# Decoder layer: attention scores of a quad in two 64-key column groups, with four small edits around it

## Chip, cores, metric

One core of one Trainium2 chip. The metric is the device time of one execution in microseconds; the median of three runs is given, and one further execution was profiled.

## What is computed

A pre-norm decoder layer on x of 4 x 1024 x 256 (batch, rows, width), all in fp32, in three residual steps:

```python
x = x + attn(layernorm(x))          # 16 heads of 16, hyperbolic distance in place of a dot product
x = x + xattn(layernorm(x), ctx)    # 16 heads of 64 over 77 context rows
x = x + ffn(layernorm(x))           # one of 8 experts per batch element, 256 -> 1024 -> 256, relu
```

The first attention's weights are softmax(-arccosh(1 + 2 |q-k|^2 / ((1-|q|^2)(1-|k|^2)))) over the 1024 keys. Where all norms are large (a flag computed on the chip), the kernel takes a short form: with features of 18 values per head, one matmul gives z for each pair of query and key, and the weight is linear in z and sqrt(z^2 - 1). The linear part is summed exactly through a small matrix Gm, the rest by weighing with the square root.

## The kernel before

**Batches.** The four batch elements ("batches" 0 to 3) run one after another. Each has three stages: the self-attention in 64 *quads*, the exchange attention over the context (in the code `x_...`) in 8 tiles of 128 rows, and the front of the next batch (norm, transposes, q/k/v, features, turns). The expert layer of batch b-1 is not a stage of its own: its matmuls stand beside the quads of batch b. That of batch 3 comes last.

**A quad.** A quad is four heads (a group g) x 128 keys (kt) x 512 queries (qh); kt runs fastest, so 8 quads share one accumulator, bank 6 of PSUM. `scores(q)` (L1301) does four matmuls, one per head j, from the 18 rows 32j to 32j+17 of kT and qT (a row group of the array each), with 128 keys as columns of the stationary operand, into four banks: 0, 1 and a pair that alternates (2, 3 or 4, 5). ScalarE squares bank 0 (L532), in every fourth quad banks 0 and 1 in one operation; otherwise VectorE moves bank 1 (L889) and squares it (L896). VectorE moves the pair (L891) and GpSimd squares it (L416). ScalarE then takes the root of all four (L540), two quads later. `weigh(q)` (L1316) multiplies the roots by v in four column groups of 32, and at kt = 0 puts the Gm term (L1312) ahead. Scores of quad q+1 wait for the square and the move of banks 0 and 1 of quad q.

**Order on TensorE** (written out by hand, `batch` of the TensorE block). For each q: `scores(q)`; then in batch 0 `weigh(q-4)`, and in the others two `weigh` at every even q; then `beside(q)`: in batches 1 to 3 at odd q two slots of the expert's hidden layer (`hidden_part`, L1242, four column groups of 32) or of its second layer (`y_part`, L1269). Slots 0 to 3 of the hidden layer stand beside quad 0, behind a wait for Gm. In batch 0 a Gm matmul run (L1224) stands there. At q = 45 and 47 output projections (L1329), at q = 53 and 55 (`TURN_AT`) transposes of the next norm (L1158) take the place, and ScalarE moves these out (L487).

**The jump.** Quad 0 stands ahead of a branch on the flag (`pe.If(fast == 0)`), all other quads behind it, in the Else part.

**Exchange attention.** Per tile t: `x_scores(t)` (L1388, four banks), VectorE's maximum and shift (L952, L957), ScalarE's exponential (L605), VectorE's sum, reciprocal and product (L964 to L968), `x_turn(t)` (L1411) with ScalarE's copies (L599), `x_weigh(t)` over ten pieces of the keys (L1425), VectorE's residual (L973). `x_scores(t)` waits for the shift of t-1. The weighing of tile 5 (T-3) is cut: its first four pieces stand ahead of the last scores (t = 7), the other six behind.

**Front.** VectorE makes the features (L710 to L721), then norm_low and one_minus_k (L725, L727). `front_turns` transposes 16 items (L1209) through four banks, so item n waits for the copy of item n-4, and a wait counts the copies of ScalarE (`turn_s`) and VectorE (`turn_v`) apart. ScalarE copies the even items (L513), VectorE the odd ones (L733).

DMA (SyncE's queue) brings the exchange matrices, x of the next batch and the expert's weights; none of it is touched.

Of the kernel before, what the change touches and what calls it, by code (L numbers as in the profile page):

```python
# [13 lines left out]
P = 128  # L14
# [5 lines left out]
def decoder_layer(nc, x, ctx_in, wq, wk, wv, wo, Wq, Wk, Wv, Wo, bo, Wr, br, W1, b1, W2, b2, out):  # L20
# [27 lines left out]
    with ctx:  # L48
# [132 lines left out]
        def x_piece(t, i):  # L181
            return PS[:, (4, 5, 7 if t else 4)[i], :]

        def x_place(t):
            return PS[:, 3 if t == T - 2 else 6, 0:C]
# [11 lines left out]
        def hidden_place(f):  # L197
            return PS[:, 6 if f == 1 else 7, :]
# [22 lines left out]
        def second_by_scalar(q):  # L221
            return q % 4 == 3

        def by_vector(q):
# [6 lines left out]
            nlow=1, nlowT=1, flag=1, scaled=2,  # L231
            turned=4 * G, turn_s=2 * G, turn_v=2 * G, gmat=G, g_ready=G,
            scored=QUADS, squared=QUADS, z_second=by_vector(QUADS), z_pair=QUADS, z_sq_pair=QUADS,
# [42 lines left out]
        def turn_place(n):  # L276
            return PS[:, (6, 7, 2, 3)[n % 4], :]

        def after_turned(eng, n, b):
            after(eng, "turn_s", (n + 1) // 2, b)  # L280
            if n >= 2:
                after(eng, "turn_v", n // 2, b)

# [158 lines left out]
        def _(act):  # L442
# [67 lines left out]
            def front_turned(b):  # L510
                for n, (w, g, half) in list(enumerate(TURNS))[0::2]:
                    after(act, "turned", n + 1, b)
                    act.activation((qT, kT)[w][:, g, half * 512:(half + 1) * 512], turn_place(n), ACT.Copy  # L513
                                   ).then_inc(sem["turn_s"], 1)
# [146 lines left out]
        def _(dve):  # L661
# [68 lines left out]
            def front_turned(b, half):  # L730
                for n, (w, g, _) in list(enumerate(TURNS))[half * 2 * G + 1:(half + 1) * 2 * G:2]:
                    after(dve, "turned", n + 1, b)
                    dve.tensor_copy((qT, kT)[w][:, g, half * 512:(half + 1) * 512], turn_place(n)  # L733
                                    ).then_inc(sem["turn_v"], 1)
# [339 lines left out]
        def _(pe):  # L1074
# [173 lines left out]
            def hidden_beside(b, s):  # L1248
                if s % 2 == 0:
                    f = s // 2  # L1250
                    if f == 0:
                        after(pe, "b1_out", 1, b)
                    elif f == 2:
                        after(pe, "h_act", 1, b)
                        after(pe, "h_dve", 1, b)
                    elif f > 2:
                        after(pe, "h_act" if f % 2 else "h_dve", (f + 1) // 2, b)
                hidden_part(b, s, hidden_place(s // 2), 4)

# [23 lines left out]
            def batch(b):  # L1283
                def scores(q):
# [15 lines left out]
                    for j, bank in ((0, 0), (1, 1), (2, pair_bank(q)), (3, pair_bank(q) + 1)):  # L1300
                        mm = pe.matmul(PS[:, bank, :], kT[j * S:j * S + NF, g, kt * P:(kt + 1) * P],  # L1301
                                       qT[j * S:j * S + NF, g, qh * QW:(qh + 1) * QW], start=True, stop=True)
                    mm.then_inc(sem["scored"], 1)
# [187 lines left out]
                for t in range(3, T):  # L1491
                    if t == TH:
                        after(pe, "xt", TH, b)
                    x_scores(t, range(3))
                    if t < T - 1:
                        x_turn(t - 1, range(1))
                    x_scores(t, range(3, 4))
                    if t == T - 1:
                        x_weigh(t - 2, range(4, PT))
                    x_turn(t - 1, range(3) if t == T - 1 else range(1, 3))  # L1500
                    x_weigh(t - 1, range(4) if t == T - 2 else range(PT))
                after(pe, "shifted", T, b)
# [80 lines left out]
```

## Time and profile before

| | |
|---|---|
| median of 3 runs | 1398.29 us (1398.21 to 1398.56) |
| the profiled execution | 1400.48 us |
| its span, first to last instruction | 1398.6 us |
| TensorE busy (PE), weight loads (PEld) | 1345.8, 682.8 us |
| VectorE, ScalarE, GpSimd busy | 1029.0, 864.0, 617.8 us |
| mean granted TensorE clock | 0.991 |

All times of rows come from the profiled execution and count from its first instruction. An fp32 matmul stands there as two passes, each with a weight load (PEld); passes on different tiles of the array (`18*128` is 18 rows by 128 columns) overlap. A timeline line merges neighbours of one source line: its length reaches to the end of the last. `[0.50 <-X]` is idle time before the line and what ended it.

### The profile page before, as it was taken

The page shows a single profiled execution, that of the slowest core. Times are in us where ns is not written, and L with a number is a line of the kernel's source. Part 1 is how long each engine was busy: PE and PEld are TensorE (multiplying, and loading weights), DVE is VectorE, ACT ScalarE, POOL GpSimd, SP SyncE. Part 2 cuts the span into 40 slices and gives each one's busy share as a digit, 9 for nine tenths or more (in the row PEclk, how much of TensorE's full clock was granted, in tenths as well). Part 3 has the DMA queues.
Part 4 walks back from the last instruction along what each step waited for, and adds up shares of the span by engine and source line. Part 5 has one row for each costly group of instructions (what it writes and reads, how often), then busy time and mean ns, then how long its engine had stood idle before and what let it go on. Part 6 is the DMA issues. An engine that isn't in the chain of part 4 may idle for free.

```text
span 1398.6 us, 23927 instructions
## 1 busy us (share of the span) xinstructions
PE 1345.8 (96%) x9744; PEld 682.8 (49%) x9744; DVE 1029.0 (74%) x1576; ACT 864.0 (62%) x900; POOL 617.8 (44%) x334
## 2 busy tenths in 40 slices
PE   7999999899999999999999999999999999999979
PEld 5672222487732233377652233368772233358737
DVE  1568999778758888777867878877868788967721
ACT  4539998633458888832448888842438888853310
POOL 1118898400148778600128867810107876930010
PEclk9999999999999999999999999999999999999989
DMA  6830000000300000010030000010040000000010
GB/s 172 270 124 1 2 1 1 2 0 1 128 12 1 2 1 16 2 46 1 6 133 1 1 2 16 2 47 0 1 138 2 1 1 16 1 17 1 1 64 30
DMA packets 38554, 44.24 MB, mean 32 GB/s; under 512 B 5633, under 2 KB 35545, under 8 KB 38425
## 3 DMA queue, kind: packets, MB, share of 16 engines
q1 hardware_dynamic: 38425, 42.48, 9.3%
q8 instruction: 86, 1.41, 0.4%
q14 instruction: 43, 0.35, 0.1%
HBM read 28.18 MB, written 14.29 MB: 30 GB/s over the span
## 4 chain that ended last, share of the span: by engine, by line
PE 84%; ACT 5%; issue 5%; DVE 4%; POOL 2%; DMA 0%; ACTq 0%; SPq 0%; DVEq 0%
PE PS L1301 16%; PE PS L1316 13%; PE PS L1388 10%; PE PS L1425 10%; PE PS L1269 8%; PE PS L1242 8%; PE PS L1180 4%; PE PS L1411 2%; PE PS L1312 2%; ACT arena_t L532 2%; PE PS L1329 2%; PE PS L1224 2%; ACT arena_t L540 2%; PE PS L1209 1%; PE PS L1095 1%
## 5 line engine op out<-in xcount | busy, mean ns | idle before, releaser
L416 POOL TENSOR_TENSOR arena_t<-arena_t 128x1024 f32<-128x1024 f32 x256 | 556.3, 2177 | 306.1 <-DVE arena_t L891 303.5
L540 ACT ACTIVATE arena_t<-arena_t 128x2048 f32<-128x2048 f32 x256 | 487.9, 1909 | 1.3 <-POOL arena_t L416 0.6
L891 DVE TENSOR_SCALAR arena_t<-PS 128x1024 f32<-128x1024 f32 x256 | 311.0, 1215 | 18.7 <-PE PS L1301 18.6
L1301 PE MATMUL PS<-kq 18*128 18x512 f32 x2048 | 292.6, 640 | 22.5 <-ACT arena_t L532 12.6
L532 ACT ACTIVATE arena_t<-PS 128x512 f32<-128x512 f32 (+1 forms) x256 | 181.0, 707 | 133.7 <-PE PS L1301 129.6
L1316 PE MATMUL PS<-arena_t,v_aug 128*32 128x512 f32 x2048 | 253.5, 599 | 2.8 <-ACT arena_t L540 2.8
L889 DVE TENSOR_SCALAR arena_t<-PS 128x512 f32<-128x512 f32 x192 | 131.8, 686 | 95.6 <-PE PS L1301 94.3
L1301 PEld LDWEIGHTS PS<-kq 18*128 18x128 f32 x2048 | 80.7, 183 | 210.6 <-issue 117.5
L392 POOL MEMSET arena_a<- 128x3328 f32 (+1 forms) x8 | 14.7, 1834 | 306.1 <-PE PS L1425 253.3
L1425 PE MATMUL PS<-arena_m,arena_a 128*128 128x256 f32 (+1 forms) x640 | 144.8, 380 | 0.4
L1388 PE MATMUL PS<-arena_m,x_xT 128*128 128x308 f32 x512 | 141.4, 424 | 2.5 <-DVE arena_t L957 2.5
L599 ACT ACTIVATE arena_a<-PS 128x512 f32<-128x512 f32 (+1 forms) x96 | 46.1, 524 | 153.8 <-PE PS L1411 153.6
L1316 PEld LDWEIGHTS PS<-arena_t,v_aug 128*32 128x32 f32 x2048 | 54.2, 109 | 171.4 <-issue 122.6
L896 DVE TENSOR_TENSOR arena_t<-arena_t 128x512 f32<-128x512 f32 x192 | 134.2, 699 | 0.0
L1242 PE MATMUL PS<-x_xT,arena_w 128*32 128x512 f32 (+1 forms) x832 | 124.9, 609 | 3.9 <-DMA arena_w<-in_L_ffn_W_dram 3.9
L1425 PEld LDWEIGHTS PS<-arena_m,arena_a 128*128 128x128 f32 (+1 forms) x640 | 119.0, 190 | 17.3 <-ACT arena_a L599 1.9
L1269 PE MATMUL PS<-arena_w,arena_a 128*32 128x256 f32 (+1 forms) x1664 | 121.6, 381 | 0.0
L1388 PEld LDWEIGHTS PS<-arena_m,x_xT 128*128 128x128 f32 x512 | 95.2, 190 | 36.4 <-DVE arena_t L957 4.1
L1269 PEld LDWEIGHTS PS<-arena_w,arena_a 128*32 128x32 f32 (+1 forms) x1664 | 69.7, 116 | 66.7 <-issue 37.7
L605 ACT ACTIVATE arena_t<-arena_t 128x1232 f32<-128x1232 f32 x32 | 39.4, 1231 | 61.9 <-DVE arena_t L957 61.8
L1242 PEld LDWEIGHTS PS<-x_xT,arena_w 128*32 128x32 f32 (+1 forms) x832 | 33.4, 117 | 85.9 <-issue 77.3
L964 DVE TENSOR_REDUCE psumr<-arena_t 128x16 f32<-128x1232 f32 x32 | 45.7, 1428 | 31.4 <-ACT arena_t L605 31.4
(118 smaller groups left out, 1240.8 us busy)
## 6 DMA issues: line engine op xcount, KB each, us to landing
arena_m<-m_cols_dram SPq DMA_DIRECT2D x4, 1232.0 KB
arena_m<-n_rows_dram SPq DMA_DIRECT2D x4, 1152.0 KB
arena_w<-in_L_ffn_W_dram SPq DMA_DIRECT2D x4, 1024.0 KB, 8.9
arena_w<-in_L_ffn_W_dram SPq DMA_DIRECT2D x4, 896.0 KB, 5.1
m_cols_dram<-kq SPq DMA_DIRECT2D x4, 616.0 KB, 6.3
n_rows_dram<-kq SPq DMA_DIRECT2D x8, 308.0 KB
m_cols_dram<-arena_t SPq DMA_DIRECT2D x4, 616.0 KB, 6.6
n_rows_dram<-arena_t SPq DMA_DIRECT2D x8, 308.0 KB
```

The source lines that it names most:

```text
L416: pool.tensor_tensor(zt, zt, zt, ALU.mult).then_inc(sem["z_sq_pair"], 1)
L532: act.activation(root[:, q % NBUF, 0:n * QW], PS[:, 0:n, :].rearrange("p j q -> p (j q)"), ACT.Square, bias=1.0).then_inc(sem["squared"], 1)
L540: act.activation(root[:, q % NBUF, :], root[:, q % NBUF, :], ACT.Sqrt, bias=-1.0).then_inc(sem["rooted"], 1)
L889: dve.tensor_scalar(z_second, PS[:, 1, :], 0.0, 1.0, ALU.max, ALU.add).then_inc(sem["z_second"], 1)
L891: dve.tensor_scalar(root[:, q % NBUF, 2 * QW:4 * QW], PS[:, pair_bank(q):pair_bank(q) + 2, :].rearrange("p j q -> p (j q)"), 0.0, 1.0, ALU ...
L896: dve.tensor_tensor(z_second, z_second, z_second, ALU.mult).then_inc(sem["z_sq_second"], 1)
L1242: mm = pe.matmul(bank[j * n:(j + 1) * n, :], W1_sb[:, c, ft * P + j * n:ft * P + (j + 1) * n], xT[:, c, half * 512:(half + 1) * 512], star ...
L1269: last = pe.matmul(place[j * n:(j + 1) * n, :], hT[:, f, t * P + j * n:t * P + (j + 1) * n], W2_sb[:, f, :], start=(f == 0), stop=(f == FT ...
L1301: mm = pe.matmul(PS[:, bank, :], kT[j * S:j * S + NF, g, kt * P:(kt + 1) * P], qT[j * S:j * S + NF, g, qh * QW:(qh + 1) * QW], start=True, ...
L1316: mm = pe.matmul(acc[j * S:(j + 1) * S, :], v_aug[:, kt, 4 * g + j, :], root[:, q % NBUF, j * QW:(j + 1) * QW], start=False, stop=(kt == T ...
L1388: last = pe.matmul(PS[:, i, 0:4 * NK], xT[:, c, t * P:(t + 1) * P], Mb[:, c, 4 * i * NK:4 * (i + 1) * NK], start=(c == 0), stop=(c == CT - 1))
L1425: last = pe.matmul(x_place(t), pT[0:n, t % 2, k, :], Nb[0:n, k, :], start=(k == 0), stop=(k == PT - 1))
```

## The change

Five edits. Scores of every quad but the first are done in two column groups of 64 keys. Slots 0 to 3 of the hidden layer, beside quad 0, are done in one column group of 128 in place of four of 32. Item 1 of the turns is copied by ScalarE. Quad 55 is no longer one of those whose second tile ScalarE squares. The weighing of tile 5 in the exchange attention has six pieces ahead of the last scores in place of four.

```diff
+        AHEAD = 6
...
         def second_by_scalar(q):
-            return q % 4 == 3
+            return q % 4 == 3 and q not in TURN_AT
...
-            turned=4 * G, turn_s=2 * G, turn_v=2 * G, gmat=G, g_ready=G,
+            turned=4 * G, turn_s=2 * G + 1, turn_v=2 * G - 1, gmat=G, g_ready=G,
...
+        def turned_by_scalar(n):
+            return n == 1 or n % 2 == 0
+
         def after_turned(eng, n, b):
-            after(eng, "turn_s", (n + 1) // 2, b)
-            if n >= 2:
-                after(eng, "turn_v", n // 2, b)
+            by_scalar = sum(turned_by_scalar(i) for i in range(n))
+            after(eng, "turn_s", by_scalar, b)
+            if n > by_scalar:
+                after(eng, "turn_v", n - by_scalar, b)
...
             def front_turned(b):
-                for n, (w, g, half) in list(enumerate(TURNS))[0::2]:
+                for n, (w, g, half) in enumerate(TURNS):
+                    if not turned_by_scalar(n):
+                        continue
...
-                for n, (w, g, _) in list(enumerate(TURNS))[half * 2 * G + 1:(half + 1) * 2 * G:2]:
+                for n, (w, g, _) in list(enumerate(TURNS))[half * 2 * G:(half + 1) * 2 * G]:
+                    if turned_by_scalar(n):
+                        continue
...
-                hidden_part(b, s, hidden_place(s // 2), 4)
+                hidden_part(b, s, hidden_place(s // 2), 4 if s >= len(hidden_slots(0)) else 1)
...
-                        mm = pe.matmul(PS[:, bank, :], kT[j * S:j * S + NF, g, kt * P:(kt + 1) * P],
-                                       qT[j * S:j * S + NF, g, qh * QW:(qh + 1) * QW], start=True, stop=True)
+                        n = P // 2 if q else P
+                        for keys in range(0, P, n):
+                            mm = pe.matmul(PS[keys:keys + n, bank, :],
+                                           kT[j * S:j * S + NF, g, kt * P + keys:kt * P + keys + n],
+                                           qT[j * S:j * S + NF, g, qh * QW:(qh + 1) * QW], start=True, stop=True,
+                                           skip_group_check=n < P)
...
                     if t == T - 1:
-                        x_weigh(t - 2, range(4, PT))
+                        x_weigh(t - 2, range(AHEAD, PT))
                     x_turn(t - 1, range(3) if t == T - 1 else range(1, 3))
-                    x_weigh(t - 1, range(4) if t == T - 2 else range(PT))
+                    x_weigh(t - 1, range(AHEAD) if t == T - 2 else range(PT))
```

## Rows read from the trace of the kernel before

**Rows 1.** The page: busy time, and the chain that ended last, by engine.
```profile
PE 1345.8 (96%) x9744; PEld 682.8 (49%) x9744; DVE 1029.0 (74%) x1576; ACT 864.0 (62%) x900; POOL 617.8 (44%) x334
...
PE 84%; ACT 5%; issue 5%; DVE 4%; POOL 2%; DMA 0%; ACTq 0%; SPq 0%; DVEq 0%
```

**Rows 2.** Windows; columns: stretch, length, busy of PE, PEld, DVE, ACT, POOL, clock.
```profile
112.00:250.00 138.00, 126.25 (x952) 31.53 (x952) 129.18 (x169) 132.89 (x113) 121.24 (x59) 1.00 0.01 1
...
415.00:480.00 65.00, 65.00 (x540) 16.45 (x540) 53.20 (x69) 56.85 (x50) 53.62 (x30) 1.00 0.01 1
```

**Rows 3.** Timeline of TensorE, batch 1; columns: start, length, engine, line.
```profile
420.87 1.14 PE L1301 MATMUL PS<-kq 18*128 18x512 f32 x8
...
421.94 1.92 PE L1242 MATMUL PS<-x_xT,arena_w 128*32 128x512 f32 x16
...
423.79 1.14 PE L1301 MATMUL PS<-kq 18*128 18x512 f32 x8
```

**Rows 4.** Timeline of the weight loads of the same hidden run.
```profile
421.94 0.16 PEld L1242 LDWEIGHTS PS<-x_xT,arena_w 128*32 128x32 f32 x8 [0.76 <-issue]
...
422.39 0.13 PEld L1242 LDWEIGHTS PS<-x_xT,arena_w 128*32 128x32 f32 x4 [0.30 <-issue]
...
422.82 0.13 PEld L1242 LDWEIGHTS PS<-x_xT,arena_w 128*32 128x32 f32 x4 [0.30 <-issue]
```

**Rows 5.** Groups by line and form: the weight loads of weighing.
```profile
L1316 PEld LDWEIGHTS PS<-arena_t,v_aug 128*32 128x32 f32 x2048 | 54.2, 109 | 171.4 <-issue 122.6 <-ACT arena_t L540 46.7
```

**Rows 6.** Timeline of TensorE around the jump behind quad 0, batches 0 to 3.
```profile
92.49 2.05 PE L1224 MATMUL PS<-v_aug,arena_a 128*128 128x128 f32 x16
...
96.53 1.55 PE L1301 MATMUL PS<-kq 18*128 18x512 f32 x8 [1.99 <-issue]
...
390.97 3.64 PE L1242 MATMUL PS<-x_xT,arena_w 128*32 128x512 f32 x32
...
395.99 1.14 PE L1301 MATMUL PS<-kq 18*128 18x512 f32 x8 [1.37 <-issue]
...
405.38 1.14 PE L1301 MATMUL PS<-kq 18*128 18x512 f32 x8 [0.38 <-ACT arena_t L532]
...
723.21 1.14 PE L1301 MATMUL PS<-kq 18*128 18x512 f32 x8 [1.13 <-issue]
...
730.70 1.14 PE L1301 MATMUL PS<-kq 18*128 18x512 f32 x8 [0.37 <-ACT arena_t L532]
...
1048.41 1.14 PE L1301 MATMUL PS<-kq 18*128 18x512 f32 x8 [1.01 <-issue]
```

**Rows 7.** Windows behind the jump of batch 1, same columns as rows 2.
```profile
398.00:399.00 1.00, 1.00 (x8) 0.31 (x5) 1.00 (x2) 0.00 (x0) 0.00 (x0) 0.50 0.00 0
```

**Rows 8.** Timeline of the front of batch 0, turns: PE, DVE and ACT.
```profile
81.75 2.35 PE L1209 MATMUL PS<-ident,arena_a 128*128 128x128 f32 x20
...
82.47 0.60 ACT L513 ACTIVATE kq<-PS 128x512 f32<-128x512 f32 x1
...
83.26 0.60 ACT L513 ACTIVATE kq<-PS 128x512 f32<-128x512 f32 x1 [0.19 <-PE PS L1209]
...
83.77 1.28 DVE L733 COPY kq<-PS 128x512 f32<-128x512 f32 x2
...
84.59 1.50 PE L1209 MATMUL PS<-ident,arena_a 128*128 128x128 f32 x12 [0.50 <-DVE kq L733]
```

**Rows 9.** Timeline of batch 1 at quads 55 and 56.
```profile
561.22 1.03 ACT L532 ACTIVATE arena_t<-PS 128x1024 f32<-128x1024 f32 x1
...
562.31 1.14 PE L1301 MATMUL PS<-kq 18*128 18x512 f32 x8 [0.69 <-ACT arena_t L532]
```

**Rows 10.** Timeline of batch 1, end of the exchange attention.
```profile
658.54 4.42 PE L1388 MATMUL PS<-arena_m,x_xT 128*128 128x308 f32 x16 [0.62 <-DVE arena_t L957]
...
662.90 0.75 DVE L670 BATCH_NORM_STATS2 stats<-x 128x6 f32<-128x256 f32 x2
...
663.68 1.44 DVE L952 TENSOR_REDUCE pmax<-PS 128x16 f32<-128x1232 f32 x1
```

## The prediction

> **What bounds the kernel now.** I read the page first. TensorE is busy 96% of the span and holds 84% of the chain that ended last [rows 1], so a microsecond saved on TensorE counts wherever nothing else ends last. Next the windows by stage: from quad 7 to 28 of batch 1 PE is busy 65.00 of 65 us, with ScalarE at 56.85, VectorE at 53.20 and GpSimd at 53.62, while in batch 0, which has no expert layer to do beside its quads, PE has 126.25 of 138 and ScalarE 132.89 [rows 2]. So batches 1 to 3 run at PE's pace and batch 0 at ScalarE's.
>
> The timeline of one PE-bound quad gives the anatomy: scores at 420.87, two slots of hidden work at 421.94, the next scores at 423.79. That is 1.07 + 1.85 = 2.92 us [rows 3]. An fp32 matmul runs as two passes (x8 for four calls). In the hidden work, passes of four 32-column tiles follow each other by 0.43 (422.39 to 422.82), but the first takes 0.45 (421.94 to 422.39) [rows 4]: loading 32 columns shows for some 0.02 to 0.03. Four passes end at 421.94 + 0.45 + 3 x 0.43 = 423.68, and the next scores start at 423.79: 0.11 is lost where the shape of the tiles changes. So scores are 2 x 0.43 of streaming, 0.11 for the change of shape behind them, and 0.10 to 0.11 for the first load of 128 columns, four times that of 32 columns.
>
> **Part 1, scores on two column groups.** A quad behind the first has 8 score calls of 64 columns in place of 4 of 128: 16 passes for 8, 252 times. If all eight tiles stream together, streaming is unchanged, and the exposed first load halves, 0.107 to 0.053. Against that stand four more tiles to start: four loads of 109 ns take 0.13 together [rows 4, 5], so a further tile starts 7 ns later, and the last of eight ends 4 x 7 = 27 ns later. Net 0.027 per quad. The Trainium skill (TensorE: Matmul & The Clock Gate, "The mechanism") has neighbouring tiles start about 4 ns apart. By that figure the net would be 0.037 and this term 6.9 us; the trace's 7 ns decides.
>
> No row shows a 64-column tile on 18 rows. Bounds: 0.053 a quad if the extra tiles start for nothing; for the other side see the rivals. I take 0.027, made of the two rows nearest to it. Of 189 such quads in batches 1 to 3 some three wait for ScalarE (behind the jump and at the two turns), so 186 x 0.027 = **5.0 us** (0 to 9.9). ScalarE, the next engine, has 8 of 65 us free [rows 2], so it takes nothing back. In batch 0 the square ends last, which covers nearly all; only around each new accumulator, where PE has four more matmuls, does the gain get through: **0.5 us** (0 to 2).
>
> **Part 2, long passes at the jump.** The four hidden slots beside quad 0 go from 32 passes (64 instructions with their loads) to 8 passes of 128 columns (16 instructions). Behind them comes the branch into the quads. In batch 0, where 16 passes stand ahead of it, the first scores behind it start 96.53 - 92.49 = 4.04 after the run began; in batch 1, with 32 passes, 395.99 - 390.97 = 5.02, with PE idle for 1.37; in batches 2 and 3 the idle is 1.13 and 1.01 [rows 6], so 4.78 and 4.66. I read this as: the branch takes its time whatever PE does, and is reached later when more instructions are ahead of it. With 8 passes it should be reached no later than in batch 0: at least 0.98 + 0.74 + 0.62 = 2.3 saved. At most all the idle goes, 3.5, less the longer first load (0.08 each): 3.3. I take the middle, **2.8 us**. The long run itself lasts 3.6 us as before, since eight passes stream as long as eight groups of four. Batch 0 has no hidden work, and its idle of 1.99 stays [rows 6].
>
> The granted clock was 0.50 from 398 on, after the 1.37 idle of batch 1 [rows 7], the 1.2 GHz level. From quad 1 to quad 4 it took 405.38 - 395.99 = 9.39 us, in batch 2 730.70 - 723.21 = 7.49, so the fall cost 1.9 [rows 6]. Without the idle I expect no fall there: 1.9 us in an execution that had it.
>
> **Part 3, the copies at the turns** (front_turned). Item 1 goes from VectorE to ScalarE. VectorE takes it at 83.77, behind L718 to L727, and PE waits: 20 transposes from 81.75, the next at 84.59, idle 0.50 [rows 8]. Pitch is (2.35 - 1.50) / 8 = 0.106, so the 20 were through at 83.88 and PE slipped by 0.7. ScalarE has item 0 at 82.47 and item 2 only at 83.26 [rows 8], so item 1 is out by 83.7 and item 2 by 84.2; VectorE starts item 3 at 83.77 and is in time for item 7. Four fronts show the same gap: 4 x 0.65 = **2.6 us** (0 to 2.8). What would be late next is item 4 on ScalarE (84.7), wanted at 85.2.
>
> **Part 4, quad 55.** Its second square leaves ScalarE, so its L532 does one tile in place of the two at 1.03, some 0.4 less, and VectorE gets two operations more. Scores of quad 56 sat 0.69 for ScalarE in batch 1 [rows 9]. They would then start when VectorE's second tile is out, some 0.3 earlier, but VectorE comes over a microsecond later to quad 56's tiles, so quad 57 may wait instead. Zero there (-0.3 to +0.3 each); in batch 0, where ScalarE ends last, **0.4 us**.
>
> **Part 5, last exchange scores (AHEAD = 6).** PE waits 0.62 before the last scores for VectorE's shift [rows 10]. Two more pieces of L1425 (0.43 each) fill that, and the last scores start 0.07 late. But in batches 0 to 2 VectorE first does statistics and begins the shift of tile 7 at 663.68, though the scores were out by 662.9 [rows 10], and PE's next turns wait for that chain. So the fill is worth nothing, and costs nothing but 0.07 in batch 3. Zero; nothing is queued behind a new wait, as the second piece of the copy has long landed. No DMA moves.
>
> **Sum:** 5.0 + 0.5 + 2.8 + 2.6 + 0.4 = 11.3 us, and 1.9 more in an execution with the fallen clock. The profiled execution took 1400.48 (span 1398.6), so for it 1387.3. The median of the runs shown is 1398.29, 2.19 less than the profiled one; that is about the price of the one clock fall, so I assume that the timed runs lack it, and subtract 11.3: **1387.0 us**.
>
> **Rivals.**
> *A, slower: the two tiles of one row group do not stream together.* The pair for one head reads the same 18 rows of q. If the second tile waited for the first, each pass would double: 0.86 more per quad, less the 0.03. Batches 1 to 3: 189 x 0.83 = 157 us. Batch 0: PE would need 1.90 + 0.96 = 2.86 against the 2.44 of now (138 us over 113/2 quads, two ScalarE operations each [rows 2]), 26 more. With the other parts' 6.3 gained, 1575 us. It decides from 1.10 us a score group on. Against it: L1242's four tiles share all 128 rows and one moving operand and still follow at 0.43 a pass [rows 4]. For it: those are of one shape, with full rows. The skill's same section has a load overlap running matmuls only where its row group differs. Here the trace disagrees, as the loads at 422.39 [rows 4] fall into running matmuls of the same rows. A milder form, four tiles at a time, would cost about half: 1480. Chance 0.08 together.
> *B, the split is worth nothing or a little less:* loads of one row group go one after another, so the first pass again waits for 2 x 0.053, and the last tile ends 14 ns later. Batches 1 to 3: +2.6 instead of -5.0, so 1394.6; with the split at zero 1392. Against it: 0.45 for a first pass of four tiles on the same rows [rows 4]. Chance 0.15.
> *C, the jump stays as long:* the branch cannot start before the wait for Gm ahead of the hidden work, or the fetch behind it takes longer with 32 instructions a group. 1389.8, inside the range. Chance 0.15.
> *D, extra tiles free and all idle gone:* 5.0 + 0.5 more, and the clock fall if the timed runs had it: 1379.6 to 1381.5. Chance 0.15.
>
> **Numbers.** The forecast holds 0.47, A 0.08, B 0.15, C 0.15, D 0.15. The range leaves out A and the edges of B and D: 1379.5 to 1393.5. A measurement of this kernel can tell 0.2% (2.8 us) from no change. Faster: all but A and a third of B, 0.87; within 0.2%: 0.05; slower: 0.08.
>
> **What would show it.** After: scores-to-next-run 1.04 in place of 1.07, with x16; quads of batches 1 to 3 at 2.90; batch 0's length nearly as before; idle behind quad 0 under 0.5; no 0.50 gap in the L1209 transposes; the 0.62 gone, and as much idle again at the last turn. Wrong would be a score group over 1.10, or a fall of the clock in batches 1 to 3.

## The result, and the profile after

The changed kernel takes 1402.88 us (median of 20 runs, 1393.68 to 1408.94), the kernel before took 1398.42 in its 20 runs beside it. The ratio is 1.0027, 95% interval 1.0016 to 1.0038: slower, where 1387.0 was forecast, and outside the range. The profiled execution took 1399.10 (span 1397.3), one of the shorter ones.

The page, busy time and chain of the kernel after [before: rows 1], and then two windows by stage, whose columns are those of [rows 2]:

```profile
PE 1342.6 (96%) x11688; PEld 668.2 (48%) x11688; DVE 1037.3 (74%) x1580; ACT 865.1 (62%) x904; POOL 620.4 (44%) x334
...
PE 80%; POOL 6%; DVE 5%; issue 4%; ACT 4%; DMA 1%; ACTq 0%; SPq 0%; POOLq 0%; DVEq 0%
```

```profile
112.00:250.00 138.00, 125.56 (x1368) 26.93 (x1360) 129.58 (x170) 131.08 (x111) 121.60 (x59) 0.98 0.01 2
415.00:480.00 65.00, 65.00 (x720) 14.66 (x712) 53.52 (x69) 56.71 (x48) 53.11 (x31) 1.00 0.01 1
...
559.80:563.20 3.40, 3.40 (x28) 0.59 (x16) 3.40 (x4) 3.30 (x4) 2.75 (x2) 0.50 0.00 0
```

PE's busy time fell by 3.2 us and the middle of batch 1 is as full as before. What is new stands in the chain and in the clock: GpSimd's share of the chain went from 2% to 6%, PE's from 84% to 80%, and the granted clock is at 0.50, the 1.2 GHz level, for 3.4 us in the middle of batch 1, at 559.8. There are such falls in batches 2 and 3 as well (884.1 and 1215.2), and one of 6.8 us in batch 0, at 242.4. Before there was none near quad 55 in any batch.

Four parts look as forecast. One quad of batch 1, and the jump behind quad 0 of that batch, in the timeline of PE (columns: start, length, engine, line, operation):

```profile
392.02 3.70 PE L1253 MATMUL PS<-x_xT,arena_w 128*128 128x512 f32 x8
395.65 1.11 PE L1314 MATMUL PS<-kq 18*64 18x512 f32 x16
...
418.49 1.11 PE L1314 MATMUL PS<-kq 18*64 18x512 f32 x16
419.54 1.92 PE L1253 MATMUL PS<-x_xT,arena_w 128*32 128x512 f32 x16
421.39 1.11 PE L1314 MATMUL PS<-kq 18*64 18x512 f32 x16
```

The scores have sixteen passes and the next run starts 1.05 behind them, against 1.07 [rows 3]; the quad takes 2.90, against 2.92 there (2.93 on average). Behind the long run of eight passes the scores follow with no idle: from the start of the run it is 3.63 us, against 5.02 [rows 6], and the fall of the clock behind it [rows 7] is gone. The first turns of batch 0, and then the end of the exchange attention of batch 1:

```profile
82.90 2.78 PE L1220 MATMUL PS<-ident,arena_a 128*128 128x128 f32 x24
```

```profile
656.98 4.34 PE L1403 MATMUL PS<-arena_m,x_xT 128*128 128x308 f32 x16
661.15 1.89 PE L1440 MATMUL PS<-arena_m,arena_a 128*128 128x256 f32 x8
662.88 1.25 PE L1426 MATMUL PS<-ident,arena_t 128*128 128x128 f32 x10
665.10 3.26 PE L1440 MATMUL PS<-arena_m,arena_a 128*128 128x256 f32 x14 [0.96 <-DVE arena_t L968]
```

The gap of 0.50 between the 20th and the 21st transpose [rows 8] is closed, and the 0.62 in front of the last exchange scores [rows 10] too; but behind them PE now sits 0.96 for VectorE.

The fifth part does not. Batch 1 at quads 55 and 56, all engines; the row of 560.34 is from the timeline of GpSimd alone:

```profile
556.85 1.68 DVE L907 TENSOR_TENSOR arena_t<-arena_t 128x512 f32<-128x512 f32 x1
...
558.45 0.68 DVE L900 TENSOR_SCALAR arena_t<-PS 128x512 f32<-128x512 f32 x1
559.05 1.21 DVE L902 TENSOR_SCALAR arena_t<-PS 128x1024 f32<-128x1024 f32 x1
...
559.23 1.51 PE L1314 MATMUL PS<-kq 18*64 18x512 f32 x16 [1.08 <-ACT arena_t L541]
...
560.18 0.68 DVE L907 TENSOR_TENSOR arena_t<-arena_t 128x512 f32<-128x512 f32 x1
...
560.34 2.27 POOL L423 TENSOR_TENSOR arena_t<-arena_t 128x1024 f32<-128x1024 f32 x1
...
560.68 3.17 PE L1331 MATMUL PS<-arena_t,v_aug 128*32 128x512 f32 x16
560.78 2.11 DVE L795 TENSOR_TENSOR pair_rows<-rows_of,recip_den 128x256 f32<-128x256 f32 x1
...
562.82 0.68 DVE L900 TENSOR_SCALAR arena_t<-PS 128x512 f32<-128x512 f32 x1
...
563.78 1.11 PE L1314 MATMUL PS<-kq 18*64 18x512 f32 x16
```

Read it in order. VectorE's square of quad 54's second tile (L907, 556.85) takes 1.68 where this operation mostly takes 0.68: it runs beside a square of GpSimd that lasts from 556.09 to 557.98. So VectorE moves quad 55's second tile only at 558.45 (L900). Before the change ScalarE squared that tile straight away; now the scores of quad 56 wait for the move, which ends 0.10 ahead of them, and PE idles for 1.08. (The row names ScalarE, but its square of quad 55 was through at 558.42.)

Then VectorE squares quad 55's second tile itself (L907, 560.18). Its share of the attention rows (L795), which it does in every eighth quad, quad 55 among them, comes behind that, at 560.78. By then GpSimd has begun its square of quad 55's pair (560.34). The share takes 0.41 to 0.99 us in all other quads; here it takes 2.11 and ends at 562.89, 0.28 behind GpSimd's square. Only then does VectorE take up quad 56's tiles (562.82).

The scores of quad 57 start at 563.78, 4.55 behind those of quad 56. In this batch the share is not alone in that: the clock is down from 559.8 on, before the share begins, and PE's own weighing (L1331, 560.68) takes 3.17 in place of 1.92, until 563.85. Elsewhere each cause is seen alone. In batch 1 of e3 (below) the granted clock is 1.00 throughout quad 56, the share stands in the same way, and PE sits idle for 1.39 until VectorE has moved quad 56's tile (L900); the quad takes 4.36 there:

```profile
563.04 1.92 PE L1331 MATMUL PS<-arena_t,v_aug 128*32 128x512 f32 x16
...
563.54 2.11 DVE L795 TENSOR_TENSOR pair_rows<-rows_of,recip_den 128x256 f32<-128x256 f32 x1
...
565.57 0.68 DVE L900 TENSOR_SCALAR arena_t<-PS 128x512 f32<-128x512 f32 x1
...
566.35 1.12 PE L1314 MATMUL PS<-kq 18*64 18x512 f32 x16 [1.39 <-issue]
```

(`issue` stands where the profile names no wait; the move ends 0.10 before these scores start.)

Over the whole run the share has these shortest, middle and longest times (in ns), first after and then in the kernel without the reassignment (e1 below):

```profile
L795 DVE TENSOR_TENSOR pair_rows<-rows_of,recip_den x32: 414/514/2112, 136.7 to 1243.7; 128x256 f32<-128x256 f32 x32
```

```profile
L795 DVE TENSOR_TENSOR pair_rows<-rows_of,recip_den x32: 415/510/1025, 135.8 to 1233.9; 128x256 f32<-128x256 f32 x32
```

The 2.11 stands once in each batch after, in quad 55, and in no other quad.

### The profile page after: what moved, and what is told of

Its sections match the earlier page's. It is cut to its first block, busy times and chain, and to the rows that moved or that the text cites. A ratio compares the mean times of both kernels' runs of the same rounds, so it can differ in the third digit from the quotient of the medians.

```text
span 1397.3 us, 27815 instructions
## 1 busy us (share of the span) xinstructions
PE 1342.6 (96%) x11688; PEld 668.2 (48%) x11688; DVE 1037.3 (74%) x1580; ACT 865.1 (62%) x904; POOL 620.4 (44%) x334
## 3 DMA queue, kind: packets, MB, share of 16 engines
q8 instruction: 101, 1.65, 0.5%
## 4 chain that ended last, share of the span: by engine, by line
PE 80%; POOL 6%; DVE 5%; issue 4%; ACT 4%; DMA 1%; ACTq 0%; SPq 0%; POOLq 0%; DVEq 0%
PE PS L1314 14%; PE PS L1331 12%; PE PS L1440 10%; PE PS L1403 9%; PE PS L1253 8%; PE PS L1280 8%; POOL arena_t L423 4%; PE PS L1191 4%; PE PS L1426 2%; PE PS L1235 2%; PE PS L1327 2%; PE PS L1220 2%; PE PS L1200 2%; ACT arena_t L541 2%; POOL arena_w L415 2%
## 5 line engine op out<-in xcount | busy, mean ns | idle before, releaser
L902 DVE TENSOR_SCALAR arena_t<-PS 128x1024 f32<-128x1024 f32 x256 | 311.2, 1216 | 17.3 <-PE PS L1314 17.3
L1314 PE MATMUL PS<-kq 18*64 18x512 f32 (+1 forms) x4064 | 288.0, 618 | 23.5 <-ACT arena_t L541 17.8
L1331 PE MATMUL PS<-arena_t,v_aug 128*32 128x512 f32 x2048 | 257.2, 607 | 2.8 <-ACT arena_t L549 2.8
L900 DVE TENSOR_SCALAR arena_t<-PS 128x512 f32<-128x512 f32 x196 | 134.5, 686 | 89.2 <-PE PS L1314 88.1
L1314 PEld LDWEIGHTS PS<-kq 18*64 18x64 f32 (+1 forms) x4064 | 61.2, 131 | 212.8 <-issue 120.9
L1331 PEld LDWEIGHTS PS<-arena_t,v_aug 128*32 128x32 f32 x2048 | 54.6, 110 | 180.6 <-issue 119.5
L907 DVE TENSOR_TENSOR arena_t<-arena_t 128x512 f32<-128x512 f32 x196 | 138.7, 707 | 0.0
```

What stands on the lines that cost most here:

```text
L900: dve.tensor_scalar(z_second, PS[:, 1, :], 0.0, 1.0, ALU.max, ALU.add).then_inc(sem["z_second"], 1)
L902: dve.tensor_scalar(root[:, q % NBUF, 2 * QW:4 * QW], PS[:, pair_bank(q):pair_bank(q) + 2, :].rearrange("p j q -> p (j q)"), 0.0, 1.0, ALU ...
L907: dve.tensor_tensor(z_second, z_second, z_second, ALU.mult).then_inc(sem["z_sq_second"], 1)
L1314: mm = pe.matmul(PS[keys:keys + n, bank, :], kT[j * S:j * S + NF, g, kt * P + keys:kt * P + keys + n], qT[j * S:j * S + NF, g, qh * QW:(qh ...
L1331: mm = pe.matmul(acc[j * S:(j + 1) * S, :], v_aug[:, kt, 4 * g + j, :], root[:, q % NBUF, j * QW:(j + 1) * QW], start=False, stop=(kt == T ...
```

## The experiments

All ratios are to the kernel before, run on the same chip in the same job. "Quads 55 and 56" are the times from their scores to the next.

**1. Which part costs it.** e1 is the changed kernel with quad 55's second square given back to ScalarE; e2 is the kernel before with that one edit alone.

```diff
-            return q % 4 == 3 and q not in TURN_AT
+            return q % 4 == 3
```

> The changed kernel with quad 55 given back: ScalarE squares two tiles there as before. Theory 1 (quad 55's second tile puts VectorE behind GpSimd's run of squares, PE then idles over 1 us before quad 56 and the clock falls, 2.0 us a batch and more): 1388 to 1392, quads 55 and 56 back at 2.4 and 2.9 us, no clock fall there. Theory 2 (AHEAD gathers the idle of the last exchange scores at the last turns and the clock falls there in other executions): still over 1396. Theory 3 (the split costs by its instructions): unchanged, 1400 or more.

> The kernel before with quad 55's second square on VectorE and nothing else. Theory 1: slower than before, 1402 to 1410 against 1398.4, with a clock fall at quad 56 in most batches. Theories 2 and 3: within 2 us of before.

e1: 1387.84 (1386.80 to 1393.27), ratio 0.9936 [0.992, 0.9951], 10.5 below the 1398.3 of before. e2: 1409.52, ratio 1.0078 [1.0065, 1.0091]. The one edit costs 11 us alone and, between e1 and the changed kernel, 15.0 by the medians (12.7 by the ratios). The other four together give 10.5 by the medians, where 10.9 were forecast. One thing expected of e2 did not come: the clock fell in batch 0 alone (for 13.7 us, from 243.6), at quad 56 of no later batch, and quad 56 took 4.36 in each of those with the clock at full speed. The same place in e1:

```profile
555.62 1.03 ACT L541 ACTIVATE arena_t<-PS 128x1024 f32<-128x1024 f32 x1
556.27 1.21 DVE L902 TENSOR_SCALAR arena_t<-PS 128x1024 f32<-128x1024 f32 x1
...
556.71 1.12 PE L1314 MATMUL PS<-kq 18*64 18x512 f32 x16 [0.74 <-ACT arena_t L541]
557.41 0.97 DVE L795 TENSOR_TENSOR pair_rows<-rows_of,recip_den 128x256 f32<-128x256 f32 x1
...
559.61 1.11 PE L1314 MATMUL PS<-kq 18*64 18x512 f32 x16
```

VectorE has two operations fewer and goes from the pair (L902) straight to the share, which is over before GpSimd starts this quad's square. Quads 55 and 56 take 2.44 and 2.90, against 2.77 and 4.55 after.

**2. The other parts, with and without that edit.** e3 (AHEAD back to 4) and e4 (scores in one column group again) undo one part of the changed kernel. e5 to e8 do so in the kernel of e1: the split, the long passes, the copies at the turns, AHEAD. The edits in turn are AHEAD (e3, e8), the split (e4, e5), the passes (e6) and the copies (e7):

```diff
-        AHEAD = 6
+        AHEAD = 4
...
-                        n = P // 2 if q else P
+                        n = P
...
-                hidden_part(b, s, hidden_place(s // 2), 4 if s >= len(hidden_slots(0)) else 1)
+                hidden_part(b, s, hidden_place(s // 2), 4)
...
-            turned=4 * G, turn_s=2 * G + 1, turn_v=2 * G - 1, gmat=G, g_ready=G,
+            turned=4 * G, turn_s=2 * G, turn_v=2 * G, gmat=G, g_ready=G,
...
-            return n == 1 or n % 2 == 0
+            return n % 2 == 0
```

> The changed kernel with four pieces ahead of the last exchange scores as before. Theory 2: 1394 to 1398, the 0.62 idle is back before the last scores and the 0.96 before the last turns gone. Theories 1 and 3: within 2 us of the changed kernel's 1402.9.

> The changed kernel with all scores in one column group of 128 keys. If the split is worth its 0.03 us a quad (theory 1): 5 to 7 us slower than the changed kernel, 1408. Theory 3 (the doubled instructions cost at the jump or in fetching): as fast as the changed kernel or faster, 1402 or less, and the idle behind quad 0 of batch 0 back at 2.0 from 2.5.

> The changed kernel without the quad 55 edit and without the split, against 1387.8 with the split. Split worth its 0.027 a quad: 5.5 us slower, 1393.3. Split worth nothing by itself, as the comparison with quad 55's edit in place had it: 1388.

> The changed kernel without the quad 55 edit and with short passes beside quad 0. Long passes worth the branch reached earlier: 2.8 to 3.3 us slower plus a clock fall now and then, 1391 to 1393, idle behind quad 0 back at 1.0 to 1.4. Rival, the branch waits for Gm anyway: 1388.

> The changed kernel without the quad 55 edit and with item 1 of the turns on VectorE. Worth 0.65 in each of four fronts: 1390.4. Rival, batch 0 is bound by the stores ahead of the front and ScalarE behind it, so only three fronts count: 1389.8.

> The changed kernel without the quad 55 edit and with four pieces ahead of the last exchange scores. My sum has the edit at zero: 1387 to 1389. Rival, the idle gathered behind the last scores lets the clock fall there: 1385 to 1386, faster than 1387.8.

| kernel | median us | ratio | 95% interval |
|---|---|---|---|
| e3 | 1403.34 | 1.0038 | 1.0022 to 1.0054 |
| e4 | 1402.49 | 1.0028 | 1.0014 to 1.0041 |
| e5, e1 without the split | 1391.92 | 0.9947 | 0.9928 to 0.9965 |
| e6, e1 with short passes | 1393.28 | 0.9948 | 0.9931 to 0.9966 |
| e7, e1 without the move of the copy | 1391.94 | 0.9942 | 0.9925 to 0.996 |
| e8, e1 with AHEAD = 4 | 1389.45 | 0.9925 | 0.9909 to 0.9941 |

The medians put the split, the long passes and the copies at 4.1 to 5.4 us each, but the intervals of e5 to e8 overlap that of e1, so the sizes are taken from the traces. Quad 0 to quad 63 of a batch takes 189.13 us in batches 1 and 2 of e1 and 190.49 and 190.48 in e5: the split gives 1.36 in each. In batch 3 it is 190.80 and 190.48: a stall in e1 (part 6) takes the gain back. Quad 0 takes 4.70 in all three in e1 and 5.60, 5.97 and 5.87 in e6: 3.3 for the long passes. From quad 63 to quad 0 of the next batch e7's turns wait again; by the same stretch after against before (132.15, 132.99, 132.99 against 132.84, 133.70, 133.69) the move gives 0.7 each, as it does between e1 and e7 (132.99 against 133.68 in batches 1 and 2). e8 against e1 and e3 against after show nothing for AHEAD. e4 and the changed kernel are equal in time, where 5 to 7 us between them were expected. The traces say why. With both edits VectorE's square of quad 54 takes 1.68, and PE idles for 1.08 before quad 56; in e2, which like e4 has no split, that square takes 0.88, and PE idles for 0.46 in both. There GpSimd's square is 1.56 us old when VectorE's begins, in the changed kernel 0.76. So quad 55 takes 2.19 in e4 and 2.77 with the split, and the clock does not fall in batches 1 to 3 of e4 as it does in those of the changed kernel. While quad 55's edit is in, what the split saves is lost there, and an undo of one part in the changed kernel shows less than the same undo in e1.

In e3 one sees what the wait does in batch 0, where PE has no expert layer to do beside the quads. First the timeline at quad 57, then two windows:

```profile
238.52 2.11 DVE L795 TENSOR_TENSOR pair_rows<-rows_of,recip_den 128x256 f32<-128x256 f32 x1
...
241.33 1.12 PE L1314 MATMUL PS<-kq 18*64 18x512 f32 x16 [1.65 <-ACT arena_t L541]
```

```profile
236.00:243.00 7.00, 5.35 (x68) 1.38 (x60) 6.89 (x9) 6.33 (x7) 6.94 (x5) 1.00 0.00 0
243.00:256.00 13.00, 12.41 (x83) 2.02 (x80) 9.25 (x12) 9.32 (x8) 8.26 (x5) 0.50 0.00 1
```

PE sat idle for 1.65 us, and 1.8 us later the clock was at 0.50 and stayed there for 13.7 us. Batch 0 takes 171.76 us from quad 0 to quad 63 in e3, 171.60 in e4, 171.19 in e2, and 164.34 in e1: 7 us are lost in this one batch. The profiled execution of the changed kernel had half of that fall (6.8 us, 166.93), which fits its lying below its median.

**3. Is GpSimd late because of its norm tiles?** Just before quad 55 GpSimd also does four norm tiles (L415). The theory was that they put its squares behind. e9 is the changed kernel and e10 is e1, both with those four tiles left out (the normalised x of the first half is then not written).

```diff
-                    pool.tensor_scalar(x_hat[:, t, :], X[b % 2][:, t, :], meanvar[:, 0, t, 0:1], rstd[:, 0, t, :],
-                                       ALU.subtract, ALU.mult).then_inc(sem["xhat1"], 1)
+                    pool.sem_inc(sem["xhat1"], 1)
```

> The changed kernel, quad 55's edit in it, with GpSimd's four norm tiles beside quads 49 to 52 left out (they are not computed, only reported as done). Theory 1a (VectorE's share of the sums and its squares of quads 54 and 55 stand until GpSimd's running square ends, and GpSimd runs its squares without a gap there because the norm tiles have put it behind): no operation of VectorE over 1.3 us at quads 54 to 56, quads 55 and 56 at 2.1 to 2.4 and 2.9, and within 1 us of the twin that has quad 55 given back. Rival 1b (two more operations are simply too much for VectorE at the turns, whatever GpSimd does): still 2 us a batch slower than the twin, quad 56 over 4 us.

> The twin of the last: norm tiles left out too (not computed), quad 55 given back to ScalarE. Both theories: 1384 to 1388; the wait of 0.7 ahead of quad 56's scores for ScalarE stays.

e9: 1395.99, ratio 0.9987 [0.9975, 1.0]; e10: 1387.48, ratio 0.9928 [0.9912, 0.9944]. With GpSimd no longer behind, the edit still costs 8.5 us between the two, and the share still stands:

```profile
558.35 0.68 DVE L906 TENSOR_TENSOR arena_t<-arena_t 128x512 f32<-128x512 f32 x1
...
558.51 2.27 POOL L422 TENSOR_TENSOR arena_t<-arena_t 128x1024 f32<-128x1024 f32 x1 [0.32 <-DVE arena_t L901]
558.94 2.12 DVE L794 TENSOR_TENSOR pair_rows<-rows_of,recip_den 128x256 f32<-128x256 f32 x1
...
560.99 0.68 DVE L899 TENSOR_SCALAR arena_t<-PS 128x512 f32<-128x512 f32 x1
...
561.76 1.12 PE L1313 MATMUL PS<-kq 18*64 18x512 f32 x16 [1.39 <-issue]
```

That half of the theory fell. GpSimd waited for VectorE here ([0.32 <-DVE]), began the moment the pair was out, and the share came 0.43 behind. The scores of quad 57 start 0.10 behind VectorE's move of quad 56's tile (L899), at full clock. Quads 55 and 56 take 2.02 and 4.36, so the share alone costs 1.46 in quad 56, of which quad 55 gives 0.42 back. The norm tiles only change how much is lost: with them quad 54's square stands too.

**4. The order on VectorE, and the quad.** e13 keeps the edit and puts quad 55's share ahead of its square. e14 gives VectorE quad 51 (no share) in place of quad 55, e15 quad 47 (a share, no turn of x; the second edit with 47 for 51).

```diff
+                        if q == TURN_AT[1]:
+                            share(i)
                         if not second_by_scalar(q):
...
-                            elif at == 4:
+                            elif at == 4 and q != TURN_AT[1]:
```

```diff
-            return q % 4 == 3 and q not in TURN_AT
+            return q % 4 == 3 and q != 51
```

> The changed kernel, where VectorE does quad 55's share ahead of its square of the second tile. Theory (the square put the share behind the start of GpSimd's square, and the share then stood until that ended): the share takes 0.6 to 1.0 us where it took 2.11, quads 55 and 56 together take 5.2 to 5.8 us where they took 7.32, and the time is 1386 to 1391 us. The square may now stand until GpSimd's ends, as it comes later: if it does, 1390 to 1397 us. Rival (one square more on VectorE is the cost, wherever it stands): 1398 to 1404 us, with the quads at 7 us and over.

> The changed kernel, where quad 51 and not quad 55 has its second tile on VectorE; quad 51 has no share of the attention rows. Theory (the share behind the square is what costs): no period above 3.2 us around quad 51, and 1387 to 1390 us, as without the reassignment. Rival b (a third square in a row on VectorE costs it, in whatever quad): a period of 4 us and over behind quad 51 and 1398 to 1404 us.

> The changed kernel, where quad 47 and not quad 55 has its second tile on VectorE; quad 47 has a share and lies at no turn of x. Theory: VectorE's share in quad 47 stands for 2.0 to 2.3 us, a quad behind it takes over 4 us, and the time is 1396 to 1404 us. Rival c (quad 55 alone, by the transposes of x beside it): no period above 3.2 us there, and 1387 to 1390 us.

e13: 1403.04 (1400.35 to 1407.08), ratio 1.0023 [1.0008, 1.0038]. No gain at all; I had given 1397 as the worst if the square stood instead. In batch 1:

```profile
564.88 0.41 DVE L795 TENSOR_TENSOR pair_rows<-rows_of,recip_den 128x256 f32<-128x256 f32 x1
...
565.21 2.38 DVE L910 TENSOR_TENSOR arena_t<-arena_t 128x512 f32<-128x512 f32 x1
...
568.26 0.27 PEld L1316 LDWEIGHTS PS<-kq 18*64 18x64 f32 x16 [2.27 <-issue]
```

The share has its own 0.41, and the square behind it takes 2.38 in place of 0.68. Whichever of the two comes second stands; quad 56 takes 4.37, at full clock. Order alone does not help, since GpSimd starts as soon as the pair is out and only one of the two gets in ahead.

e15: 1405.74, ratio 1.004 [1.0025, 1.0055], some 2 us above the range I had given. The share of quad 47 stands in the same way, and the turn of x has no part in it:

```profile
541.79 0.68 DVE L907 TENSOR_TENSOR arena_t<-arena_t 128x512 f32<-128x512 f32 x1
542.39 2.11 DVE L795 TENSOR_TENSOR pair_rows<-rows_of,recip_den 128x256 f32<-128x256 f32 x1
...
546.96 0.17 PEld L1314 LDWEIGHTS PS<-kq 18*64 18x64 f32 x3 [3.27 <-issue]
```

e14: 1395.67 (1391.10 to 1397.96), ratio 0.9969 [0.9956, 0.9982], 7.8 above e1 by the medians and 4.6 by the ratios, and above the 1387 to 1390 expected. In batches 1 and 2 it is nearly as the theory had it: 189.53 us against e1's 189.13, so 0.4 a batch, where quad 55 costs 1.98 and quad 47 2.33 (191.11 and 191.46). (Quad 52 takes 4.16, over the 3.2 of the expectation, but it takes 3.76 in e1 too.) But batch 0 takes 174.29, 10 us more than e1's, and the theory had no word for that:

```profile
231.51 1.89 POOL L423 TENSOR_TENSOR arena_t<-arena_t 128x1024 f32<-128x1024 f32 x1
232.09 1.86 DVE L907 TENSOR_TENSOR arena_t<-arena_t 128x512 f32<-128x512 f32 x1
...
234.63 1.94 PE L1327 MATMUL PS<-kq,Gm 128*32 128x512 f32 x8 [2.37 <-DVE rows_of L786]
```

There a GpSimd square that was late (behind a norm tile) began before VectorE's own square, which then stood; PE sat 2.37 idle, and the clock was down for 10.2 us from 233.4. So it is not the share as such: VectorE's squares, which read SBUF twice as the share does, stand as well when they start while a GpSimd square runs.

**5. Take the GpSimd square away.** In e16, the changed kernel, and e17, the kernel of e1, GpSimd squares 16 of the 1,024 columns of quad 55's pair; the rest of it stays unsquared.

```diff
-                        pool.tensor_tensor(zt, zt, zt, ALU.mult).then_inc(sem["z_sq_pair"], 1)
+                        n = 16 if q == TURN_AT[1] else 2 * QW
+                        pool.tensor_tensor(zt[:, 0:n], zt[:, 0:n], zt[:, 0:n], ALU.mult).then_inc(sem["z_sq_pair"], 1)
```

> The changed kernel, where GpSimd's square of the third and fourth tiles of quad 55 covers 16 of 1,024 columns (the rest stays unsquared, in each batch). Theory (the share stands for GpSimd's square): the share of quad 55 takes 0.4 to 1.0 us where it took 2.11, quads 55 and 56 together take at most 5.8 us where they took 7.32, and the time is 1386 to 1392 us. Rival (VectorE's own queue is late in quad 55, with GpSimd or without): quad 56 still takes over 4 us, and the time stays at 1398 to 1404 us. Between them, if the share stands for GpSimd's square of quad 54 that still runs: 1392 to 1398 us.

> Its twin without the reassignment of quad 55, the same 16 columns. Theory: within 3 us of the kernel above, 1385 to 1389 us, with quads 55 and 56 at 5.0 to 5.4 us together. Rival: 9 to 15 us below the kernel above.

e16: 1395.83 (1394.86 to 1401.27), ratio 0.9983 [0.997, 0.9995]; e17: 1389.35, ratio 0.9937 [0.992, 0.9954]. In batch 1 of e16:

```profile
566.64 0.68 DVE L908 TENSOR_TENSOR arena_t<-arena_t 128x512 f32<-128x512 f32 x1
567.24 0.43 DVE L796 TENSOR_TENSOR pair_rows<-rows_of,recip_den 128x256 f32<-128x256 f32 x1
```

With both operations still on VectorE the share is back at 0.43, and quads 55 and 56 take 2.77 and 2.90 in batches 1 and 3. VectorE's own queue is no cause of the long quad 56, then; GpSimd's square is. In batch 2 the clock fell at 888.6, and quad 56 took 4.54 though the share took 0.43: the fall alone costs about as much as the share alone. In batch 0 the share falls on another quad's square (242.43, 2.11 again) and the clock falls for 13.7 us, batch 0 being 171.64 long against 164.46 in e17. With batches 2 and 3 that makes the 6.5 us between the twins: the third case of the expectation, not the first.

Put side by side, batch 1 of each kernel, in us; the last column counts the falls of the clock in quad 56 or 57 in batches 1 to 3:

| kernel | idle before quad 56 | quad 55 | quad 56 | falls |
|---|---|---|---|---|
| before | 0.69 | 2.42 | 2.92 | 0 |
| e1, without quad 55's edit | 0.74 | 2.44 | 2.90 | 0 |
| e2 and e4, no split | 0.46 | 2.19 | 4.36 | 0 |
| e9, no norm tiles | 0.31 | 2.02 | 4.36 | 1 |
| e3 | 1.08 | 2.78 | 4.36 | 2 |
| e13, share first | 1.08 | 2.78 | 4.37 | 1 |
| e16, short pair square | 1.06 | 2.77 | 2.90 | 1 |
| after | 1.08 | 2.77 | 4.55 | 3 |

So three things lie in the loss against e1: 0.34 in quad 55, where the scores of quad 56 wait for VectorE behind quad 54's square; 1.46 in quad 56, where the share stands; and a fall of the clock, about 1.6 where it comes by itself. In the changed kernel the fall lies over the share's stand in batches 1 and 2 (1.98 together), and behind it in batch 3 (3.7, of which a longer stall of part 6 makes 0.3).

**6. A stall behind the branch.** In e1, batch 3, the first quad behind the branch takes 4.57 and not 2.90, in the midst of hidden work; PE waits for nothing:

```profile
1038.74 1.05 PE L1253 MATMUL PS<-x_xT,arena_w 128*32 128x512 f32 x5
1040.43 1.91 PE L1253 MATMUL PS<-x_xT,arena_w 128*32 128x512 f32 x11 [0.64 <-issue]
```

It is in neither e5 (no split) nor before, so the split may bring it, by more instructions ahead of that place. All twelve kernels kept with both the long passes and the split from quad 1 on have it in batch 3 (this quad takes 4.0 to 4.9), and e4, without the split, does not. e11 (e1 with the split from quad 4 on) and e12 (the same with AHEAD = 4) try that.

```diff
-                        n = P // 2 if q else P
+                        n = P // 2 if q >= 4 else P
```

> The changed kernel, quad 55 given back, split only from quad 4 on. If the 1.2 us without instructions behind the jump of batch 3 comes from more instructions at the jump: quad 1 of batch 3 back from 4.57 to 2.92 us, total 1386 to 1387 against 1387.8 to 1389.4. Rival, the stall has to do with where code lies and only moves: the same 1388 to 1389, with a stall elsewhere.

> As the last, with four pieces ahead of the last exchange scores. I take the sixth piece as worth nothing: within 1 us of the last run. Rival, it costs by gathered idle: 1 us or more faster.

e11: 1389.19, ratio 0.9932 [0.9913, 0.9951]; e12: 1388.56, ratio 0.9927 [0.9913, 0.9941]. Batch 3's quad is back at 2.92, but batch 2's now takes 4.13 in e11 and 3.31 in e12. The stall moved and the time did not change. It is worth some 1.7 us (batch 3 is 190.80 long in e1, 189.13 without it). That it is a late arrival of instructions is argued from "issue" and from its moving with their count; no run shows it.

## Why the prediction was wrong

**The step that failed is Part 4, quad 55.** It said "They would then start when VectorE's second tile is out, some 0.3 earlier, but VectorE comes over a microsecond later to quad 56's tiles, so quad 57 may wait instead. Zero there (-0.3 to +0.3 each); in batch 0, where ScalarE ends last, 0.4 us". Two things were wrong in it. The scores of quad 56 do start 0.23 earlier with the edit alone (e2, 2.19 for 2.42), but not in the changed kernel, where they start 0.35 later (2.77), as quad 54's square stands 1.68 ahead of the move they wait for. And that quad 57 may wait was seen, but its price was not worked out. The two added operations were taken at their own lengths and the rest of VectorE's quad as fixed. But quad 55 is one of the quads with a share, and until the change every one of those had its second tile squared on ScalarE, so VectorE never had square and share in one quad. With both, the second falls behind the start of GpSimd's square and stands: 1.46 us in quad 56. And behind PE's longer idle stretches the clock fell, a loss for which Part 4 had no term. Against a forecast of zero the edit cost 1.98 us in each of batches 1 and 2, where the fall covers the share, 3.7 in batch 3 (0.3 of it in the stall of part 6), and in batch 0 (a gain of 0.4 forecast) 2.6 in the profiled execution and about 7 where the clock falls for 13.7 us.

A row beside [rows 9], which was not read for the prediction, pointed there:

```profile
562.43 0.97 DVE L784 TENSOR_TENSOR pair_rows<-rows_of,recip_den 128x256 f32<-128x256 f32 x1
```

The share of quad 55 takes 0.97 here, and 0.45 in the middle of its 32 runs. It starts while a square of GpSimd runs that ends at 563.13, and ends 0.28 behind it, as it does after the change.

The SBUF ports are the subject of a rule in the Trainium skill (SBUF — State Buffer, "Who interferes with whom"): a VectorE instruction with two SBUF inputs and a GpSimd instruction that reads SBUF contend for one shared pair, whoever issues first has it for the whole instruction, and the other is blocked. The trace agrees in both directions: the share ends 0.28 behind GpSimd's square (562.89 against 562.61), and GpSimd's square takes 2.27 where VectorE's was there first and 1.89 where it was not. Which operations of a kernel can meet is plain from the code; whether they do hangs on the order of their starts in each quad.

**The clock.** "Wrong would be [...] a fall of the clock in batches 1 to 3" came true, through Part 4: PE idle for 1.08 before quad 56's scores, and the clock down from 559.8, before the share had begun. None of the rivals had this mechanism: A, the one on the slow side, was about another part. How long PE idles does not by itself say whether the clock falls: it did not after 1.93 in batch 0 of e9, nor after 2.39 in batches 1 and 2 of e15, but did after the same 2.39 in batch 3. What decides it stays open.

**Part 1** held in kind: quads at 2.90 and 1.05 from scores to the next run, 0.027 a quad (2.93 to 2.90; 3.78 to 3.76). The working holds too: the second passes of a score group start 0.48 behind the first ones (421.39 to 421.87) where it was 0.53 (420.87 to 421.40), and the eight first ones start 7 ns apart. Its term was 5.0 for three batches; the traces show 1.36 in each of two, and nothing in batch 3, where the stall takes 1.7 back: 2.4 in all. Rival A is refuted by these rows; rival B too, in the quads.

**Part 2** held: 5.02, 4.78 and 4.66 from run to scores became 3.63 each; 3.6 us for the 2.8 taken (3.3 against e6), all of the idle and not the middle, so D had this right. In batch 0 the idle went from 1.99 to 2.53, not "stays". That is not the split's longer code, as C would have it: without the split it is 2.47 and 2.37 (e4, e5), and with it, but the copies as before, 1.85 (e7). Its cause stays open.

**Part 3** held: 0.7 at each of the three fronts between batches, 0.65 forecast. **Part 5** held: the 0.62 is gone, 0.96 comes back at the last turns, and the time is the same with and without it.

Without Part 4 the sum was 10.9 us; the kernel without Part 4 is 10.5 faster by the medians, and 8.9 (7 to 11) by the ratio. That the first of these is so near is in part luck: the split gave half its term, and the long passes gave more than theirs. The range failed on one term that had been called zero with bounds of 0.3, taken from no row.

## What to carry to other kernels

Before a piece of work is moved to another engine, write out everything that engine does in that very iteration, and in what order the neighbour starts: an operation that other iterations hide may be there in this one alone. In these traces VectorE's two-input operations on SBUF and GpSimd's squares behave as if they stood in one queue. Keep only one such operation of VectorE in an iteration (in e14 that cost 0.4 us in each of batches 1 and 2, but 10 us in batch 0, where a late GpSimd square met it), or put VectorE's in front of the event that releases GpSimd's, which no run here has tried for both operations. Where a change lets PE idle longer, give the clock a term of its own with a range: in batch 0 of e3 the fall cost more than the wait, and in other executions there was none. The version to keep is the change without quad 55's edit (e1, 0.9936; with AHEAD at 4 it is 0.9925, the same within the intervals), which is faster than both.

## What the runs showed that I had not expected

- A square of VectorE that starts inside a GpSimd square ends 0.55 us behind it in the rows read here and takes up to 2.38 for 0.68; a share takes up to 2.12 for 0.41. One that gets in first has its usual length (0.41 for the share in e13).
- Sixteen passes on 18x64 tiles stream as fast as eight on 18x128: another tile starts 7 ns later, and the first load shows for 0.05 us less (0.48 for 0.53).
- One idle stretch of PE of 1.65 us in batch 0 was followed by 13.7 us at 1.2 GHz, and kernels and executions differ in it (6.8 in the profiled one of the changed kernel, none in batch 0 of e9 after 1.93).
- PE starts nothing for 1.2 us some 44 instructions behind a branch (1039.20 to 1040.43 in e1), in one batch of three, and which batch it is changed when the code ahead of that place got shorter (e11, e12).
